# Later weight transfers requested in a chain, the experts' during the recurrence steps, with new instruction orders

### Which function is being tuned?

```python
def reference(x, ctx, g_xattn, g_ffn, ...):        # x: (32, 64, 128)
    # 1: attention, 16 heads of 64; 64 keys of ctx and 128 memory keys mk, mv
    x = x + tanh(g_xattn[0]) * (softmax(q @ k_ext.T / 8) @ v_ext @ wo_w + wo_b)
    # 2: three dense layers with weights of +1 or -1, relu between (256, 512, 512, 128)
    x = x + tanh(g_ffn[0]) * s2 * dense(k2, 2 * relu(s1 * dense(k1, 2 * relu(s0 * dense(k0, [n, -n])))))
    # 3: a scan over the 64 positions
    for t in range(64):
        r = decay * r + ctx[t] * ctx[t]
        inp = (norm(x)[t] * r) @ Wi.T + bi
        gate = sigmoid(inp @ Wg.T + bg)
        state = tanh((gate * state + (1 - gate) * inp) @ A.T + inp @ Bm.T)
        out[t] = state @ Wo.T + bo
    x = x + tanh(g_xattn[1]) * out
    # 4: 32 experts (gate, up, down; 64 hidden), the top 8 of 4 groups, and a shared expert
    x = x + tanh(g_ffn[1]) * moe(norm(x))
    return x
```

### What does the change do?

SyncE asks for the second part of `mv` once the last part of the value weights has landed, and for `wo`, `l1_w`, `signs` with `bo0`, and `bo1` with the small weights of the shared expert and the router, each once the one before has landed. The 12 transfers of the experts' weights (256 KB each) wait for steps 1, 3, 5 to 23 of the scan, where they waited for score rounds 8 to 15. The four order strings are new: the same stages in another sequence. In them the projections and scores of the first rounds have changed places, GpSimd's `bo0:0` and `fk` come later, `tp:12` stands ahead of step 1 and `sc:15` behind it, and the first half's `dn:6` to `dn:8` have moved behind the last step, while `G:2,1` and `U:2,1` stand ahead of it. No computing instruction changes. The diff, with the beginning of the TensorE and GpSimd orders and what surrounds the last step:

```diff
 PE_ORDER = """
-warm:0,19 tr0:0 kp:0 qp:0 tr0:1 sc:0 qp:1 kp:1 vp:0 kp:2 kp:3 qp:2 vp:1 sc:1 sc:2 qp:3 tp:0,0 tp:0,1 vp:2 kp:4 sc:3 ou:0 qp:4 tp:1,0 vp:3 tp:1,1 kp:5
-qp:5 vp:4 tp:2,0 tp:2,1 ou:1 sc:4 sc:5 ou:2 kp:6 vp:5 qp:6 tp:3,0 tp:3,1 vp:6 kp:7 qp:7 tp:4,0 tp:4,1 ou:3 sc:6 sc:7 ou:4 tp:5,0 tp:5,1 vp:7 qg:0 pj:0
...
-tp:10,0 L3:1,0 ou:8 sc:12 sc:13 tp:10,1 T1:0 ou:9 Wi:0 R1:0 tp:11,0 tp:11,1 ou:10 sc:14 Bm:0 Zd:0 sc:15 st:1 tp:12,0 tp:12,1 pj:8 st:2 ou:11 st:3
...
-U:0,1,0 U:0,1,1 Th:8,0 warm:1,6 st:61 G:1,1,0 G:1,1,1 U:1,1,0 U:1,1,1 st:62 dn:8,0 warm:1,1 st:63 G:2,1,0 ro:2 G:2,1,1 U:2,1,0 U:2,1,1 G:3,1,0 G:3,1,1
+warm:0,19 tr0:0 kp:0 qp:0 tr0:1 kp:1 qp:1 sc:0 sc:1 kp:2 vp:0 qp:2 kp:3 vp:1 qp:3 sc:2 tp:0,0 kp:4 tp:0,1 sc:3 vp:2 ou:0 qp:4 tp:1,0 tp:1,1 vp:3 kp:5
+qp:5 tp:2,0 tp:2,1 ou:1 sc:4 sc:5 vp:4 kp:6 tp:3,0 qp:6 tp:3,1 ou:2 sc:6 kp:7 qp:7 tp:4,0 tp:4,1 vp:5 ou:3 tp:5,0 tp:5,1 vp:6 ou:4 sc:7 tp:6,0 vp:7
...
+L3:1,0 ou:8 sc:12 sc:13 T1:0 tp:10,0 tp:10,1 ou:9 Wi:0 R1:0 tp:11,0 tp:11,1 ou:10 sc:14 Bm:0 Zd:0 tp:12,0 tp:12,1 st:1 sc:15 st:2 ou:11 st:3 tp:13,0
...
+dn:4,0,0 st:61 G:2,1,1 U:2,1,0 U:2,1,1 st:62 dn:4,0,1 dn:5,0,0 dn:5,0,1 st:63 G:3,1,0 G:3,1,1 U:3,1,0 ro:2 U:3,1,1 Th:8,0 G:4,1 Th:0,1 dn:6,0,0
+dn:6,0,1 Th:1,1 dn:7,0,0 dn:7,0,1 T2:2 dn:8,0 Th:2,1 lg:2 Th:3,1 G:0,2,0 G:0,2,1 U:0,2,0 U:0,2,1 dn:0,1,0 G:1,2,0 G:1,2,1 U:1,2,0 U:1,2,1 dn:0,1,1
...
 POOL_ORDER = """
-lp:0,0 lp:0,1 nm:0,0 nm:0,1 sta:0 nm:1,0 nm:1,1 nm:2,0 nm:2,1 nm:3,0 nm:3,1 sta:1 nm:4,0 nm:4,1 nm:5,0 bo0:0 nm:5,1 sta:2 bo0:1 nm:6,0 nm:6,1 fk:0
+lp:0,0 lp:0,1 nm:0,0 nm:0,1 nm:1,0 nm:1,1 nm:2,0 nm:2,1 nm:3,0 nm:3,1 nm:4,0 nm:4,1 sta:0 nm:5,0 nm:5,1 nm:6,0 sta:1 nm:6,1 bo0:0 fk:0 nm:7,0 nm:7,1
...
                 sp.dma_start(v_w[2][:], a["v2"]).then_inc(s_v_w[2], 16)
 
-                sp.wait_ge(s_s, 3)
+                sp.wait_ge(s_v_w[2], 16)
+                sp.dma_start(mv[:, MVCUTS[1]], a["mv"][:, MVCUTS[1]]).then_inc(s_mv[1], 16)
+                sp.wait_ge(s_mv[1], 16)
                 sp.dma_start(wo[:], a["wo"]).then_inc(s_wo, 16)
-                sp.dma_start(mv[:, MVCUTS[1]], a["mv"][:, MVCUTS[1]]).then_inc(s_mv[1], 16)
-                sp.wait_ge(s_s, 4)
+                sp.wait_ge(s_wo, 16)
                 sp.dma_start(l1_w[:], a["l1_w"]).then_inc(s_l1w, 16)
+                sp.wait_ge(s_l1w, 16)
                 sp.dma_start(signs[:], a["signs"]).then_inc(s_signs, 16)
                 sp.dma_start(bo0[:], a["bo0"].partition_broadcast(P)).then_inc(s_bo0, 16)
-                sp.wait_ge(s_s, 5)
+                sp.wait_ge(s_signs, 16)
                 sp.dma_start(bo1[:], a["bo1"].partition_broadcast(P)).then_inc(s_bo1, 16)
-                sp.wait_ge(s_s, 7)
                 sp.dma_start(shared_gu[:], a["shared_gu"]).then_inc(s_ws, 16)
                 sp.dma_start(shared_down[:], a["shared_down"]).then_inc(s_wsd, 16)
                 sp.dma_start(route_w[:], a["route_w"]).then_inc(s_wr, 16)
+
                 for q in range(EQ):
                     for n, w in enumerate(("gate_w", "up_w", "down_w")):
-                        sp.wait_ge(s_s, 8 + (3 * q + n) * (NR - 8) // (3 * EQ))
+                        sp.wait_ge(s_st, 1 + 2 * (3 * q + n))
                         sp.dma_start(expert[:, n, ECUT * q:ECUT * q + ECUT], a[w][:, ECUT * q:ECUT * q + ECUT]).then_inc(s_we[n][q // 2], 16)
```

More of the change, by code:

```diff
@@ L74 @@
 PE_ORDER = """
-warm:0,19 tr0:0 kp:0 qp:0 tr0:1 sc:0 qp:1 kp:1 vp:0 kp:2 kp:3 qp:2 vp:1 sc:1 sc:2 qp:3 tp:0,0 tp:0,1 vp:2 kp:4 sc:3 ou:0 qp:4 tp:1,0 vp:3 tp:1,1 kp:5
-qp:5 vp:4 tp:2,0 tp:2,1 ou:1 sc:4 sc:5 ou:2 kp:6 vp:5 qp:6 tp:3,0 tp:3,1 vp:6 kp:7 qp:7 tp:4,0 tp:4,1 ou:3 sc:6 sc:7 ou:4 tp:5,0 tp:5,1 vp:7 qg:0 pj:0
-pj:1 pj:2 tp:6,0 tp:6,1 ou:5 sc:8 sc:9 ou:6 tp:7,0 tp:7,1 pj:3 pj:4 wg ou:7 pj:5 pj:6 pj:7 qg:1 tp:8,0 tp:8,1 T0:0 sc:10 sc:11 L1:0,0 L1:1,0 tp:9,0
-L1:2,0 L1:3,0 L2:0,0 L2:1,0 L2:2,0 L2:3,0 tp:9,1 L2:4,0 L2:5,0 L2:6,0 L2:7,0 L2:8,0 L2:9,0 L2:10,0 L2:11,0 L2:12,0 L2:13,0 L2:14,0 L2:15,0 L3:0,0
@@ L79 @@
-tp:10,0 L3:1,0 ou:8 sc:12 sc:13 tp:10,1 T1:0 ou:9 Wi:0 R1:0 tp:11,0 tp:11,1 ou:10 sc:14 Bm:0 Zd:0 sc:15 st:1 tp:12,0 tp:12,1 pj:8 st:2 ou:11 st:3
-tp:13,0 tp:13,1 st:4 ou:12 st:5 tp:14,0 tp:14,1 pj:9 st:6 ou:13 st:7 pj:10 tp:15,0 tp:15,1 st:8 ou:14 st:9 pj:11 pj:12 st:10 ou:15 st:11 pj:13 pj:14
-st:12 pj:15 warm:1,2 st:13 warm:1,5 st:14 warm:1,1 T0:1 warm:1,1 st:15 L1:0,1 L1:1,1 st:16 L1:2,1 L1:3,1 warm:1,1 st:17 L2:0,1 L2:1,1 L2:2,1 st:18
-L2:3,1 L2:4,1 st:19 L2:5,1 L2:6,1 L2:7,1 st:20 L2:8,1 L2:9,1 st:21 L2:10,1 L2:11,1 st:22 L2:12,1 L2:13,1 L2:14,1 st:23 L2:15,1 L3:0,1 st:24 L3:1,1
@@ L83 @@
-warm:1,1 st:25 warm:1,5 st:26 warm:1,1 T1:1 warm:1,1 st:27 Wi:1 st:28 R1:1 warm:1,4 st:29 warm:1,5 st:30 Bm:1 Zd:1 st:31 warm:1,4 st:32 ro:0 warm:1,3
-st:33 warm:1,5 st:34 warm:1,1 T2:0 warm:1,1 st:35 lg:0 G:0,0,0 st:36 G:0,0,1 U:0,0,0 U:0,0,1 st:37 G:1,0,0 G:1,0,1 st:38 U:1,0,0 U:1,0,1 warm:1,1
-st:39 G:2,0,0 G:2,0,1 st:40 U:2,0,0 U:2,0,1 warm:1,1 st:41 G:3,0,0 G:3,0,1 st:42 U:3,0,0 U:3,0,1 st:43 G:4,0,0 G:4,0,1 st:44 U:4,0,0 Th:0,0 Th:1,0
-st:45 U:4,0,1 G:5,0,0 G:5,0,1 st:46 Th:2,0 U:5,0,0 warm:1,1 st:47 dn:0,0,0 U:5,0,1 st:48 ro:1 st:49 dn:0,0,1 Th:3,0 G:6,0,0 st:50 G:6,0,1 dn:1,0,0
@@ L87 @@
-U:6,0,0 st:51 dn:1,0,1 U:6,0,1 Th:4,0 st:52 dn:2,0,0 G:7,0,0 dn:2,0,1 st:53 dn:3,0,0 G:7,0,1 Th:5,0 st:54 U:7,0,0 T2:1 dn:3,0,1 st:55 U:7,0,1 G:8,0
-dn:4,0,0 st:56 dn:4,0,1 lg:1 warm:1,1 st:57 dn:5,0,0 Th:6,0 dn:5,0,1 st:58 Th:7,0 dn:6,0,0 st:59 dn:6,0,1 dn:7,0,0 dn:7,0,1 st:60 G:0,1,0 G:0,1,1
-U:0,1,0 U:0,1,1 Th:8,0 warm:1,6 st:61 G:1,1,0 G:1,1,1 U:1,1,0 U:1,1,1 st:62 dn:8,0 warm:1,1 st:63 G:2,1,0 ro:2 G:2,1,1 U:2,1,0 U:2,1,1 G:3,1,0 G:3,1,1
-U:3,1,0 U:3,1,1 T2:2 Th:0,1 Th:1,1 lg:2 dn:0,1,0 G:4,1 dn:0,1,1 dn:1,1,0 G:0,2,0 G:0,2,1 U:0,2,0 U:0,2,1 G:1,2,0 G:1,2,1 U:1,2,0 dn:1,1,1 U:1,2,1
@@ L91 @@
-Th:2,1 Th:3,1 G:2,2,0 G:2,2,1 dn:2,1,0 U:2,2,0 dn:2,1,1 U:2,2,1 G:3,2,0 G:3,2,1 U:3,2,0 U:3,2,1 dn:3,1,0 dn:3,1,1 Th:4,1 Th:0,2 dn:4,1 Th:1,2 Th:2,2
-dn:0,2,0 G:4,2 dn:0,2,1 dn:1,2,0 dn:1,2,1 dn:2,2,0 Th:3,2 Th:4,2 dn:2,2,1 dn:3,2,0 dn:3,2,1 dn:4,2
+warm:0,19 tr0:0 kp:0 qp:0 tr0:1 kp:1 qp:1 sc:0 sc:1 kp:2 vp:0 qp:2 kp:3 vp:1 qp:3 sc:2 tp:0,0 kp:4 tp:0,1 sc:3 vp:2 ou:0 qp:4 tp:1,0 tp:1,1 vp:3 kp:5
+qp:5 tp:2,0 tp:2,1 ou:1 sc:4 sc:5 vp:4 kp:6 tp:3,0 qp:6 tp:3,1 ou:2 sc:6 kp:7 qp:7 tp:4,0 tp:4,1 vp:5 ou:3 tp:5,0 tp:5,1 vp:6 ou:4 sc:7 tp:6,0 vp:7
@@ new lines @@
+tp:6,1 ou:5 qg:0 pj:0 ou:6 sc:8 sc:9 tp:7,0 wg tp:7,1 pj:1 pj:2 pj:3 pj:4 ou:7 pj:5 pj:6 pj:7 qg:1 sc:10 T0:0 sc:11 L1:0,0 L1:1,0 L1:2,0 L1:3,0 tp:8,0
+tp:8,1 L2:0,0 L2:1,0 L2:2,0 L2:3,0 L2:4,0 tp:9,0 L2:5,0 L2:6,0 L2:7,0 L2:8,0 L2:9,0 L2:10,0 L2:11,0 L2:12,0 L2:13,0 L2:14,0 L2:15,0 tp:9,1 L3:0,0
+L3:1,0 ou:8 sc:12 sc:13 T1:0 tp:10,0 tp:10,1 ou:9 Wi:0 R1:0 tp:11,0 tp:11,1 ou:10 sc:14 Bm:0 Zd:0 tp:12,0 tp:12,1 st:1 sc:15 st:2 ou:11 st:3 tp:13,0
+tp:13,1 st:4 ou:12 st:5 tp:14,0 tp:14,1 st:6 ou:13 st:7 pj:8 pj:9 st:8 ou:14 st:9 tp:15,0 tp:15,1 pj:10 st:10 pj:11 pj:12 st:11 ou:15 st:12 pj:13
@@ new lines @@
+pj:14 st:13 pj:15 warm:1,2 st:14 warm:1,5 st:15 warm:1,1 T0:1 warm:1,1 st:16 L1:0,1 L1:1,1 st:17 L1:2,1 L1:3,1 warm:1,1 st:18 L2:0,1 L2:1,1 L2:2,1
+st:19 L2:3,1 L2:4,1 L2:5,1 st:20 L2:6,1 L2:7,1 L2:8,1 st:21 L2:9,1 L2:10,1 L2:11,1 st:22 L2:12,1 L2:13,1 L2:14,1 st:23 L2:15,1 L3:0,1 st:24 L3:1,1
+warm:1,1 st:25 warm:1,5 st:26 warm:1,1 T1:1 warm:1,1 st:27 Wi:1 st:28 R1:1 warm:1,4 st:29 warm:1,5 st:30 Bm:1 Zd:1 st:31 warm:1,4 st:32 ro:0 warm:1,3
+st:33 warm:1,5 st:34 warm:1,1 T2:0 warm:1,1 st:35 lg:0 G:0,0,0 st:36 G:0,0,1 U:0,0,0 U:0,0,1 st:37 G:1,0,0 G:1,0,1 warm:1,1 st:38 U:1,0,0 U:1,0,1
@@ new lines @@
+st:39 G:2,0,0 G:2,0,1 st:40 U:2,0,0 U:2,0,1 warm:1,1 st:41 G:3,0,0 G:3,0,1 st:42 U:3,0,0 U:3,0,1 warm:1,1 st:43 G:4,0,0 G:4,0,1 st:44 U:4,0,0 U:4,0,1
+st:45 G:5,0,0 G:5,0,1 st:46 Th:0,0 U:5,0,0 U:5,0,1 st:47 Th:1,0 dn:0,0,0 Th:2,0 st:48 ro:1 st:49 G:6,0,0 G:6,0,1 warm:1,1 st:50 U:6,0,0 U:6,0,1 st:51
+G:7,0,0 G:7,0,1 T2:1 st:52 Th:3,0 U:7,0,0 U:7,0,1 st:53 dn:0,0,1 dn:1,0,0 Th:4,0 st:54 lg:1 G:8,0 st:55 dn:1,0,1 dn:2,0,0 dn:2,0,1 st:56 G:0,1,0
+G:0,1,1 U:0,1,0 U:0,1,1 st:57 warm:1,1 dn:3,0,0 dn:3,0,1 Th:5,0 st:58 G:1,1,0 G:1,1,1 U:1,1,0 st:59 warm:1,2 U:1,1,1 G:2,1,0 st:60 Th:6,0 Th:7,0
@@ new lines @@
+dn:4,0,0 st:61 G:2,1,1 U:2,1,0 U:2,1,1 st:62 dn:4,0,1 dn:5,0,0 dn:5,0,1 st:63 G:3,1,0 G:3,1,1 U:3,1,0 ro:2 U:3,1,1 Th:8,0 G:4,1 Th:0,1 dn:6,0,0
+dn:6,0,1 Th:1,1 dn:7,0,0 dn:7,0,1 T2:2 dn:8,0 Th:2,1 lg:2 Th:3,1 G:0,2,0 G:0,2,1 U:0,2,0 U:0,2,1 dn:0,1,0 G:1,2,0 G:1,2,1 U:1,2,0 U:1,2,1 dn:0,1,1
+Th:4,1 G:2,2,0 G:2,2,1 dn:1,1,0 U:2,2,0 U:2,2,1 G:3,2,0 dn:1,1,1 G:3,2,1 U:3,2,0 U:3,2,1 dn:2,1,0 dn:2,1,1 dn:3,1,0 dn:3,1,1 G:4,2 Th:0,2 Th:1,2
+dn:4,1 Th:2,2 Th:3,2 dn:0,2,0 dn:0,2,1 dn:1,2,0 dn:1,2,1 Th:4,2 dn:2,2,0 dn:2,2,1 dn:3,2,0 dn:3,2,1 dn:4,2
@@ L93 @@
 """
 DVE_ORDER = """
[L95 to L106, removed]
@@ L107 @@
-uq:1,2 rt:5,2 rt:6,2 rs:2,2 rt:7,2 rt:8,2 up:2,2 rt:9,2 rt:10,2 uq:2,2 rt:11,2 up:3,2 uq:3,2 res3:1 up:4,2 uq:4,2 rt:12,2 res3:2
```

(31 more changed lines are left out.)

### What does the profiler show before the change?

How to read it: one execution, slowest core, us unless ns; L and a number is a source line. 1 busy time by engine, 2 the same in 40 slices (tenths; PEclk the granted TensorE clock), 3 DMA queues, 4 the chain that set the end, 5 groups by cost and what they waited for, 6 DMA issues and landing times.

```text
span 128.7 us, 4271 instructions; the slowest of 8 cores (126.5 to 128.7 us)
## 1 busy us (share of the span) xinstructions
PE 119.0 (92%) x1555; PEld 104.2 (81%) x1555; DVE 76.8 (60%) x316; ACT 60.2 (47%) x225; POOL 43.5 (34%) x77
## 2 busy tenths in 40 slices
PE   4989969599999999999999999999999999999981
PEld 4868657489888987789989988898989998978660
DVE  3636737277749199794343256477746566798832
ACT  4056637468593454766323333233355462354530
POOL 2304514457994425574001003010614310350700
PEclk9999999999999999999999999999999999999999
DMA  2999897002470533510000000000010000000000
GB/s 78 186 222 298 279 276 184 22 8 71 137 236 10 132 115 67 202 67 0 5 3 3 5 0 0 0 0 5 0 33 8 0 5 3 0 25 0 0 18 10
DMA packets 5044, 8.72 MB, mean 68 GB/s; under 512 B 736, under 2 KB 1824, under 8 KB 5024
## 3 DMA queue, kind: packets, MB, share of 16 engines
q1 hardware_dynamic: 5024, 8.45, 24.0%
HBM read 8.19 MB, written 0.13 MB: 65 GB/s over the span
## 4 chain that ended last, share of the span: by engine, by line
PE 82%; DVE 8%; issue 4%; ACT 3%; POOL 1%; DVEq 0%; POOLq 0%; ACTq 0%
PE bank L1006 10%; PE bank L818 7%; PE score L1032 7%; PE bank L1100 6%; PE bank L967 6%; PE score L1035 5%; PE score L890 5%; PE bank L902 5%; PE bank L919 4%; PE bank L934 3%; PE bank L868 3%; PE score L1074 3%; PE bank L833 3%; PE bank L924 2%; PE bank L842 2%
## 5 line engine op out<-in xcount | busy, mean ns | idle before, releaser
L386 POOL TENSOR_TENSOR prob<-prob,inv_sum 128x256 f32<-128x256 f32 x32 | 19.1, 615 | 22.0 <-DVE inv_sum L594 21.9
L507 ACT ACTIVATE state<-bank 128x4 f32<-128x4 f32 x64 | 11.1, 173 | 30.8 <-PE bank L1006 30.2
L716 DVE SCALAR_TENSOR_TENSOR gated<-bank,state 128x4 f32<-128x4 f32 x63 | 10.2, 161 | 21.7 <-ACT state L507 20.8
L1006 PEld LDWEIGHTS bank<-gated,half_a 128*128 128x128 f32 x126 | 18.8, 189 | 4.1 <-DVE gated L716 2.0
L1006 PE MATMUL bank<-gated,half_a 128*128 128x4 f32 x126 | 21.5, 241 | 0.2
L437 POOL TENSOR_TENSOR hid<-gu,chosen 128x256 f32<-128x256 f32 x16 | 9.7, 616 | 23.6 <-DVE gu L785 12.9
L469 ACT ACTIVATE prob<-score,row_min 128x256 f32<-128x256 f32 x32 | 15.0, 473 | 4.8 <-DVE row_min L591 3.3
L818 PE MATMUL bank<-ident 128*128 128x128 f32 x71 | 13.8, 316 | 1.8 <-POOL ident L443 1.8
L381 POOL TENSOR_TENSOR rstd<-mean_var,minus_half 128x1 f32<-128x1 f32 x9 | 5.0, 557 | 28.7 <-DVE mean_var L562 28.7
L599 DVE COPY pt<-bank 128x512 f32<-128x512 f32 x16 | 11.0, 687 | 2.9 <-PE bank L902 2.6
L1100 PE MATMUL bank<-expert,h_t 128*64 128x128 f32 (+1 forms) x96 | 12.0, 286 | 0.6 <-DVE x_q L688 0.6
(11 more groups left out here) (161 smaller groups left out, 234.1 us busy)
## 6 DMA issues: line engine op xcount, KB each, us to landing
expert<-in_gate_w SPq DMA_DIRECT2D x4, 256.0 KB, 4.0
expert<-in_up_w SPq DMA_DIRECT2D x4, 256.0 KB, 4.1
expert<-in_down_w SPq DMA_DIRECT2D x4, 256.0 KB, 3.6
q_mk<-in_q_mk SPq DMA_DIRECT2D x2, 256.0 KB, 5.9
...
```

Source lines behind the costliest of these rows:

```text
L386: nc.gpsimd.tensor_tensor(pb, pb, inv_sum[:, i % 2, e:e + 1].to_broadcast([P, KW]), ALU.mult).wait_op(s_inv, i + 1, GE).then_inc(s_pn, 1)
L507: nc.scalar.activation(of_step(state[:, h, :], t), of_step(B_Z[h][:, 0:TH], t), ACT.Tanh).wait_op(s_z, t + 1, GE).then_inc(s_st, 1)
L1006: nc.tensor.matmul(of_step(B_Z[t // SH][:, 0:TH], t), half_a[:, 0, :], gated[:, (t - 1) % 2, :], start=False, stop=True, skip_group_check= ...
```

### How long did it take before?

| what | us |
|---|---|
| median of 3 runs | 132.15 (131.19 to 133.82) |
| the profiled execution's own time | 130.27 |
| its span on the slowest core | 128.7 (cores: 126.5 to 128.7) |
| TensorE busy | 119.0 (92%) |
| VectorE busy | 76.8 (60%) |
| ScalarE busy | 60.2 (47%) |
| GpSimd busy | 43.5 (34%) |
| bytes by the main DMA queue | 8.45 MB, 24.0% of 16 engines' span |

### What was expected?

The prediction took TensorE to bound the kernel; 1.5 us won from gaps ahead of the steps less 0.3 us for stalls in them gave -1.2 us, or 131.0 us, with a range from 128.9 to 133.2.

### Did it help?

Run time went up by 1.3%.

The kernel became slower: 132.95 us (median of 20 runs) against 131.75 us of the kernel before in the same rounds, a ratio of 1.0127 with a 95% interval of 1.0079 to 1.0176. All ratios here leave out the executions that were in a slower state, on both sides, so they differ a little from the quotient of the medians. The forecast was 131.0 us, so a small gain; the time is inside its range and the direction is the wrong one.

A forecast was written before the change was run, and what follows sets the result against it.

The forecast's parts named there:

- the late delivery: Attention, eighth round: `signs` and `bo0` land near 31 us; if 2 us late, attention stalls, steps begin later: 133.5 us.
- TensorE bounds the kernel, and the stage of the steps can't be packed much closer: Scan, 54.2 to 110.7 us: TensorE busy 28.18 of the first 28.40 us, steps 0.90 us apart, little left to win.
- The gain ahead of the steps, 1.5 us of two gaps of TensorE: Ahead of 54.2 us: gaps of 1.08 us at 17.66 and 1.36 us at 25.27; 1.5 of 2.44 us won.
- 0.3 us for stalls from the experts' transfers in the steps: Scan steps: the experts' 3 MB move there from the attention, into a DMA share of 0.03; 0.3 us charged.
- The moves behind the last step nearly cancel: Some 18 us behind the last step: four expert words go ahead of it, about as much comes behind.

### Why the forecast direction was wrong

**The main cause.** The chain of requests, in which each transfer is asked for once the one before has landed, brought `signs` (the sign matrices of the dense layers) and `bo0` (a bias vector) last: by core, `signs` landed at 26.5 to 32.0 us, where it had landed near 22 us on the profiled core before. ScalarE and GpSimd run in a fixed order, and in it words (entries of the order strings) that read these two stand ahead of the eighth attention round. In the old orders they did as well, but there the two had landed long before. ScalarE came to its word at 27.1 to 28.7 us on the cores where it waited for `signs`, and GpSimd to its own at 27.3 to 29.8 us. On the slowest core ScalarE stood for 3.4 us and TensorE for 2.5 us behind it. That the late delivery is what cost is shown by two runs that changed nothing but the requests. With `signs` and `bo0` put ahead of the output weights `wo` and the scan's weights `l1_w` in the same chain, the kernel took 129.11 us instead of 132.95 us, a ratio to the kernel before of 0.977 instead of 1.013. With `signs`, `bo0` and `l1_w` asked for beside `wo`, it took 128.91 us, a ratio of 0.979. Which of `signs` and `bo0` costs more was not tried.

**TensorE bounds the kernel, and the stage of the steps can't be packed much closer: nearly right.** From first to last step it took 56.5 to 57.1 us before and 56.0 to 56.1 us after, by core, so at least 0.4 us less. The new orders bring this: with them and the old requests the stage took 56.0 to 56.1 us, with the old orders and the new requests 56.5 us or more.

**The gain ahead of the steps, 1.5 us of two gaps of TensorE: much too large.** The cause of it came about: the last value weights landed 1.6 us sooner on the core that was the slowest before (15.3 against 16.9 us, where 2 us were expected), and that core's two gaps, 1.08 and 1.36 us, are gone. But of gaps over 1 us the first had stood on that core alone and the second on three of the eight, and the slowest core after the change is another one. Five cores began their steps at 51.2 to 52.4 us, where the five earliest before began at 51.9 to 52.7 us. The other three began at 54.2, 55.7 and 56.7 us, and the last two of them also had a gap of 1.3 to 1.4 us that ended near 17.6 us, in wait for GpSimd's normalising as the gap of 1.36 us had been. Even in the two runs without the late delivery the last core to begin its steps did so at 53.8 and 54.2 us, against 54.2 us before: 0 to 0.4 us won, not 1.5.

**The step that failed: the late delivery stood in the sum at nothing.** The forecast named this mechanism, put the arrival near 31 us, just when the new orders want the two, and the time of that case at 133.5 us. Then it left the wait out of the sum, which counted 1.5 us won and 0.3 us lost. It also named GpSimd alone as the engine that waits, while on the slowest core TensorE was held up behind ScalarE. In the profiled execution all eight cores waited for `signs` or `bo0`, 0.2 to 4.3 us, and on three of them TensorE had single gaps of 1.3 to 2.5 us behind it. The need came at 27.1 to 29.8 us, sooner than the forecast had it, and the arrivals of `signs` spread over 5.5 us from core to core; the slowest core sets the time. That 132.95 us lies inside the forecast range is luck: the profiled slowest core lost 2.5 us ahead of the steps where 1.5 us were to be won, and gained 0.9 us behind their start where 0.3 us were to be lost.

**A price that was missing: the clock.** After 2.3 us of idle time in the 3.5 us from 32.0 us on, the granted clock on the slowest core fell to 0.50, the 1.2 GHz level, for about 3.4 us. Half of that, 1.7 us, is the most it can have cost. By difference to a core on which TensorE waited only 0.4 us at that place it is 0.7 us: the steps began 4.4 us later, and 3.7 us of that are more idle time of TensorE ahead of them (0.5 us before 8 us, 1.25 us between 14 and 20, 2.2 us between 32 and 38, less 0.25 us elsewhere). So the late delivery and the clock behind it make up 2.9 of the 4.4 us; the rest was lost before `signs` was wanted. The Trainium skill, page "TensorE: Matmul & The Clock Gate", section "Part 1: The HAM clock gate", says that "the default state is throttled, and activity releases the throttle"; the trace agrees in that the clock fell behind an idle stretch on this core. In 18 of the 20 executions after the change the slowest core had a mean clock under 0.99. But so it had in 14 of the 20 executions of the kernel before that ran beside the experiments, though not in its profiled one (130.27 us), so such falls were not new; over all cores they went from 25 of 160 to 47 of 160. In the two runs without the late delivery it was 2 of 8 executions, which fits that they come out 2% ahead of the kernel before while their first steps begin hardly sooner than in its profile. What held up cores of the kernel before in those executions no profile shows.

**0.3 us for stalls from the experts' transfers in the steps: they cost nothing that shows.** With a DMA share of 0.22 to 0.27 in that stage instead of 0.03, it took 56.1 us instead of 56.5 us. With the experts' requests put back alone, the kernel took 133.09 us, a ratio of 1.011, and the stage 56.0 to 56.1 us: nothing gained, nothing lost.

**The moves behind the last step nearly cancel: off by 0.5 us.** The tail is 17.4 to 17.5 us instead of 18.0 us, on every core.

**Neither half of the change gains by itself.** The new orders with the old requests gave a ratio of 1.003 (132.78 us), the old orders with the new requests 1.032 (136.81 us), and the old orders with `signs`, `bo0` and `l1_w` asked for beside `wo` 1.011 (133.53 us), where the new orders with the same requests gave 0.979. In the first of these six cores were at 126.9 us or less and two were held by a TensorE stall of 3.0 and 3.8 us whose cause is open.
